# Decoder layer on eight cores: two high parts of cross query weights made earlier, and turned weights copied ahead of a high part

### What does this kernel compute?

```
x = x + attn(layernorm(x))            # 16 query heads, 4 key heads of 128, gated causal mask
x = x + cross(layernorm(x), context)  # 16 heads of 128, queries and keys RMS-normalised
x = x + moe(layernorm(x))             # 64 experts of width 64, the top 8, and one shared expert

cross: q = rmsnorm(x @ Wq) ; k = rmsnorm(ctx @ Wk) ; v = ctx @ Wv
       out = softmax(q k^T / sqrt(128)) v @ Wo
```

### What was edited?

Three engine lists are reordered; the work is the same. ScalarE makes the high part of `cwq` 0 ahead of `exp(2)` instead of behind `exp(4)`, and that of `cwq` 1 behind `exp(4)` instead of behind `exp(6)`. GpSimd makes their low parts behind `item_norm(1)` and `item_norm(2)` instead of behind `item_norm(2)` and `item_norm(3)`. At the turn, ScalarE copies the second half of the turned weights (`weights_out(1)`) ahead of `gate_up_high(3)`.

```diff
 gpsimd:
-item_norm(1), normalise(3), normalise(4), item_norm(2), low("cwq", 0), normalise(5), norm(2), normalise(6), item_norm(3), low("cwq", 1), normalise(7), ...
+item_norm(1), low("cwq", 0), normalise(3), normalise(4), item_norm(2), low("cwq", 1), normalise(5), norm(2), normalise(6), item_norm(3), normalise(7), ...
 scalar:
-exp(2), job("fold", 2), o_hi(0), squares(1), p_hi(1), job("fold", 3), exp(3), o_hi(1), turned(0), p_hi(2), squares(2), job("fold", 4)
-exp(4), high(("cwq", 0)), job("fold", 5), o_hi(2), p_hi(3), job("fold", 6), exp(5), o_hi(3), p_hi(4), turned(1), exp(6), high(("cwq", 1)), squares(3), turned(2), o_hi(4)
+high(("cwq", 0)), exp(2), job("fold", 2), o_hi(0), squares(1), p_hi(1), job("fold", 3), exp(3), o_hi(1), turned(0), p_hi(2), squares(2), job("fold", 4)
+exp(4), high(("cwq", 1)), job("fold", 5), o_hi(2), p_hi(3), job("fold", 6), exp(5), o_hi(3), p_hi(4), turned(1), exp(6), squares(3), turned(2), o_hi(4)
...
-... route_exp(1), silu_table(), silu(0), gate_up_high(3)
-weights_out(1), table_out(), down_high(2), ...
+... route_exp(1), silu_table(), silu(0), weights_out(1)
+gate_up_high(3), table_out(), down_high(2), ...
```

More of the change, by code:

```diff
@@ L526, in _ @@
                 context_split(), low("wo", 2, [1]), low("wo", 3), key_gain(), normalise(0), low("cwk", 1), item_norm(0), normalise(1), normalise(2)
-                item_norm(1), normalise(3), normalise(4), item_norm(2), low("cwq", 0), normalise(5), norm(2), normalise(6), item_norm(3), low("cwq", 1), normalise(7), item_norm(4), item_norm(5), low("cwq", 2)
+                item_norm(1), low("cwq", 0), normalise(3), normalise(4), item_norm(2), low("cwq", 1), normalise(5), norm(2), normalise(6), item_norm(3), normalise(7), item_norm(4), item_norm(5), low("cwq", 2)
                 item_norm(6), low("cwq", 3), item_norm(7), norm(3), item_norm(8), normalise(8), item_norm(9), normalise(9), item_norm(10)
@@ L671, in _ @@
                 turned(15), p_hi(13), o_hi(12), p_hi(14), exp(15), o_hi(13), p_hi(15), o_hi(14), p_hi(16), o_hi(15), route_exp(0)
-                o_hi(16), job("rows3", 0), gate_up_high(2), down_high(1), weights_out(0), job("rows3", 1), route_exp(1), silu_table(), silu(0), gate_up_high(3)
-                weights_out(1), table_out(), down_high(2), down_high(3), silu(1), silu(2), gate_up_high(4), inner_high(0)
+                o_hi(16), job("rows3", 0), gate_up_high(2), down_high(1), weights_out(0), job("rows3", 1), route_exp(1), silu_table(), silu(0), weights_out(1)
+                gate_up_high(3), table_out(), down_high(2), down_high(3), silu(1), silu(2), gate_up_high(4), inner_high(0)
                 for i in range(LAG, DUOS - 1):
```

### What did one profiled run look like?

How to read it: one execution, slowest core, us unless ns; L and a number is a source line. 1 busy time by engine, 2 the same in 40 slices (tenths; PEclk the granted TensorE clock), 3 DMA queues, 4 the chain that set the end, 5 groups by cost and what they waited for, 6 DMA issues and landing times.

```text
span 201.6 us, 4075 instructions; the slowest of 8 cores (199.6 to 201.6 us)
## 1 busy us (share of the span) xinstructions
PE 193.2 (96%) x1450; PEld 179.2 (89%) x1450; DVE 148.7 (74%) x277; ACT 132.9 (66%) x312; POOL 106.9 (53%) x103
## 2 busy tenths in 40 slices
PE   7779999999998999999999999989999999999994
PEld 7578799999896888788899999989999999999993
DVE  2533779999988775878777877878786678888661
ACT  2368786889889756699699744586574666655530
POOL 3155747843287496564744323559655556777200
PEclk9999999999999999999999999999999999999999
DMA  5999996743300000610000099426999999610001
GB/s 134 242 325 334 339 333 189 218 163 118 137 2 0 3 0 0 252 78 0 0 0 3 9 278 325 174 68 171 237 335 373 272 215 287 147 47 10 2 3 52
DMA packets 11077, 29.61 MB, mean 147 GB/s; under 512 B 1264, under 2 KB 5424, under 8 KB 11056
## 3 DMA queue, kind: packets, MB, share of 16 engines
q1 hardware_dynamic: 10912, 29.21, 47.5%
q10 hardware_dynamic: 144, 0.13, 0.2%
HBM read 29.01 MB, written 0.33 MB: 146 GB/s over the span
## 4 chain that ended last, share of the span: by engine, by line
PE 84%; DMA 4%; DVE 4%; ACT 4%; issue 1%; SPq 1%; ACTq 0%; DVEq 0%
PE bank L119 21%; PE bank L121 20%; PE bank L120 20%; PE bank L1103 7%; DMA s_stage<-attn 4%; PE bank L1187 3%; PE bank L1117 3%; PE bank L1077 3%; PE bank L1039 1%; PE bank L1241 1%; ACT s_probs L581 1%; ACT L654 1%; DVE s_xn L710 1%; PE bank L978 1%; PE bank L1261 1%
## 5 line engine op out<-in xcount | busy, mean ns | idle before, releaser
L483 POOL TENSOR_TENSOR s_probs<-s_probs,s_rinv 128x512 f32<-128x512 f32 (+1 forms) x17 | 16.8, 990 | 20.2 <-DVE s_rinv L766 20.1
L489 POOL TENSOR_TENSOR s_item_rstd<-s_sums,s_neghalf 128x4 f32<-128x4 f32 x16 | 16.1, 1011 | 12.3 <-DVE s_sums L794 12.1
L644 ACT ACTIVATE s_silu<-bank 128x512 f32<-128x512 f32 x16 | 9.4, 596 | 19.1 <-PE bank L121 19.1
L119 PE MATMUL bank<-s_wdnH,s_innerL 128*128 128x256 f32 x64 | 18.2, 285 | 0.0
L120 PE MATMUL bank<-s_wdnL,s_innerH 128*128 128x256 f32 x64 | 18.1, 283 | 0.0
L121 PE MATMUL bank<-s_wdnH,s_innerH 128*128 128x256 f32 x64 | 18.1, 283 | 0.0
L848 DVE TENSOR_TENSOR s_act<-bank,s_silu 128x512 f32<-128x512 f32 x16 | 11.0, 688 | 9.2 <-PE bank L121 9.2
L860 DVE TENSOR_TENSOR bank<-s_act,s_shares 128x512 f32<-128x512 f32 x13 | 16.6, 1280 | 0.0
L495 POOL TENSOR_TENSOR s_wgu3L<-s_raw,s_wgu3H 128x512 fp32r<-128x512 f32 x8 | 11.1, 1409 | 7.8 <-ACT s_wgu3H L615 7.8
L841 DVE TENSOR_TENSOR s_wdnL<-s_raw,s_wdnH 128x512 fp32r<-128x512 f32 x16 | 13.7, 854 | 1.1 <-ACT s_wdnH L622 1.1
L495 POOL TENSOR_TENSOR s_wgu2L<-s_raw,s_wgu2H 128x512 fp32r<-128x512 f32 x8 | 11.0, 1401 | 4.5 <-ACT s_wgu2H L615 4.5
(11 more groups left out here) (252 smaller groups left out, 754.3 us busy)
## 6 DMA issues: line engine op xcount, KB each, us to landing
s_raw<-experts SPq DMA_DIRECT2D x16, 768.0 KB, 12.2
s_stage<-attn SPq DMA_DIRECT2D x16, 512.0 KB, 9.4
s_stage<-fold SPq DMA_DIRECT2D x8, 384.0 KB, 4.0
s_shares<-weight_table SPq DMA_DIRECT2D x8, 384.0 KB, 9.7
s_stage<-attn SPq DMA_DIRECT2D x2, 256.0 KB, 5.3
s_stage<-ctx SPq DMA_DIRECT2D x1, 256.0 KB, 8.0
s_raw<-shared SPq DMA_DIRECT2D x1, 256.0 KB, 10.4
s_shares<-weight_table SPq DMA_DIRECT2D x2, 128.0 KB, 3.0
```

The source lines that it names most:

```text
L119: nc.tensor.matmul(out, ll, rh, start=start, stop=False, skip_group_check=True)
L483: nc.gpsimd.tensor_tensor(probs, probs, unit_slot("rinv", u)[:, heads_of(i)].unsqueeze(2).to_broadcast(list(probs.shape)), ALU.mult).then_ ...
L489: nc.gpsimd.tensor_tensor(item_slot("item_rstd", r), item_slot("sums", r), s["neghalf"][:], ALU.pow).then_inc(sem["item_rstd_ready"], 1)
```

### How fast was the old version?

| | |
|---|---|
| time, median of 3 | 203.71 us (203.24 to 204.16) |
| the profiled execution | 203.37 us, span 201.6 us on the slowest core |
| TensorE matmul busy | 193.2 us (96%) |
| VectorE busy | 148.7 us (74%) |
| ScalarE busy | 132.9 us (66%) |
| GpSimd busy | 106.9 us (53%) |
| granted TensorE clock | full, all slices, all cores |
| chain that ended last | PE 84%; DMA 4%; DVE 4%; ACT 4%; issue 1% |

### What was expected?

It took TensorE as busy nearly throughout from 36 to 140 us, with 2.0 us of named waits. Gains of 0.58 at the turn and 0.95 - 0.5 = 0.45 sum to about 1.0, cut to 0.8: 202.9 us, range 202.1 to 204.0.

### Faster or slower?

Faster: a run takes 0.68% less time than it did.

The change makes the kernel faster: 201.63 us against 203.46 us, medians of 20 runs each, ratio 0.9932 with a 95% interval of 0.9912 to 0.9953. The profiled execution took 201.43 us, with a span of 199.7 us on its slowest core.

The account below looks back on a forecast made before the run.

Parts of the forecast that it names:

- The cost of the early high part: Near 39.6 us ScalarE is pushed back 0.95 us; VectorE's low part comes 0.85 us later, TensorE newly waits about 0.5 us.
- The gain in the attention: Second chunk's high part leaves ScalarE's chain to turned key and turned rows; up to 0.95 us of TensorE's waits comes back.
- The gain at the turn: Turn to the experts: copying the turned weights before the 1.05 us high part removes TensorE's 0.58 us wait before share matmuls.
- The allowance for other cores: Whole sum: other cores may keep less of the gain of about 1.0 us, so 0.8 us was forecast.
- The strongest way to a slower end: GpSimd's 2.5 us of low parts hold its turn at 50 us, early high part costs 1.5 us: 204.3 us; slower, chance 0.09.

### Why the prediction named the right waits and was too small in its sum

The main cause of the gain is TensorE's waiting removed in three places, each with a chain through ScalarE in front of it: 0.85 us before the last fold and 0.65 us before the turned rows (VectorE's normalised rows, turned by TensorE) in the attention, and 0.74 us before the first share matmuls at the turn to the experts. Against it stands a new loss of 0.77 us near 43 us. With 0.20 us more in the experts and under 0.1 us in the rest of the attention, that comes to the 1.73 us by which a typical core became shorter (166.88 to 165.15 us from its first fold to its end), and the time went from 203.46 to 201.63 us. All these are medians of the eight cores, taken from the start times of TensorE's instructions.

The forecast was a gain of 0.8 us: 0.95 in the attention less a new wait of 0.5, 0.58 at the turn, and 0.2 taken off for other cores. The attention gave 0.81 us net where 0.45 was forecast, the turn and the experts 0.94 where 0.58 was, and nothing had to be taken off. Another 0.25 us of the distance is the start of the sum, which was 203.71 us, the median of three executions, where 20 gave 203.46.

**The cost of the early high part: right in kind, too small, and one of its two waits missed.** The forecast was that 1.05 us of copying ahead of the third exponential pushes VectorE's low part of the first output back 0.85 us and makes TensorE wait about 0.5 us. That low part came 0.80 us later. TensorE lost 0.77 us in two waits, one for the low part of a fold (0.34 us of it) and one for the low part of the first output. The forecast had only the second. It also had ScalarE's idle time of 0.62 us near 43.6 us take up the rest; 0.48 us of it was still there, since it is a wait for TensorE, which came later itself. With the first chunk's high part made early and nothing else changed, the kernel took 204.24 us against 203.27: alone it is a loss.

**The gain in the attention: this step failed, by a term left out.** The forecast was at most 0.95 us, as ScalarE's chain to the turned key and the turned rows gets that much shorter. It gave 1.50 us. What was missed was a row of VectorE on the same chain: the normalised rows took 1.29 us on core 4, and the other four of that form about 0.41. GpSimd's subtraction for the second chunk had begun 0.14 us earlier, and its first half took 1.28 us; the rows ended 0.15 us after it. When GpSimd alone was made to wait until those rows were made, with everything else as before, the rows took 0.41 us, the turned rows came 0.59 us earlier, and the kernel took 202.67 us against 203.27 (ratio 0.9965). The change removes that overlap, but not by the part that looks made for it: with GpSimd's list put back to the old order, the kernel was as fast as with the change (201.50 us against 203.27), since the shorter ScalarE chain brings the rows in ahead of the low part. In the change the overlap is worth about 0.5 us of the 1.50, an estimate: the rows are 0.89 us shorter, and the fold's low part behind them ends 0.37 us (core 4: 64.16 to 64.53) before TensorE comes to the turned rows.

The Trainium skill, SBUF — State Buffer, section Who interferes with whom, says that VectorE and GpSimd share one pair of ports into SBUF, that a `tensor_scalar` may use both of VectorE's pairs, and that whoever issues first holds the shared pair for the whole instruction while the other blocks. The trace of before agrees that the rows were held up: they took 1.29 us and ended behind GpSimd's 1.28 us instruction, though by only 0.15 us, less than the 0.41 us that they take alone. The runs show that the overlap is the cause; which port it is they don't show.

**The gain at the turn: right, and too small.** The forecast was that the wait of 0.58 us for the turned weights goes, since ScalarE can copy them before a high part of 1.05 us instead of behind it. With this move alone the kernel took 202.20 us against 203.27 (ratio 0.9955). TensorE's step from turning the weights to the share matmuls shrank by 0.74 us and the stretch to the end by 0.17 to 0.20. The named idle time was too small a measure: it counts from the modelled end of the last matmul, 0.28 us after its start, while matmuls of that form start every 0.12 us. The wait is thus 0.58 + 0.28 - 0.12 = 0.74 us, which is what came back. The same holds for the two in the attention, named 0.69 and 0.41 us, where the starts of the instructions moved together by 0.85 and 0.57. In the experts, the first and the second pair of share matmuls each took 0.1 us less (0.51 and 0.50 us before, 0.40 after, core 4). Before, the second pair stood close behind its input: VectorE's copy of the last rows began at 135.07 us and took 0.41, and the pair began at 135.53; after, the copy is over at 132.72 and the pair begins at 132.99.

**The allowance for other cores: wrong.** 0.2 us was taken off since other cores might keep less. All eight show the same waits gone.

**The strongest way to a slower end did not come about.** It was that GpSimd's 2.5 us of low parts hold a normalisation at 50 us. On core 3, GpSimd makes them from 46.25 to 48.77 us, and then still waits 0.19 us for VectorE before it normalises. The sum given for this end, 2 us lost against 1.5 gained on 203.71, comes to 204.2 us and not to the 204.3 that was named.

### What carries over to other kernels?

Where an engine list is tight, a wait of TensorE is better sized from start to start of its instructions than from the idle time shown, which begins at a modelled end and here hid 0.16 us of 0.74 in one wait. When a chain is to be shortened, look at each row on it against the other rows of its form: a row that takes three times as long (1.29 against 0.41 us) is a gain of its own, and moving anything upstream may make it vanish or appear. A move that costs time alone can still stand in a pair that pays, so measure the halves as well as the whole. Here the second chunk's move was not run without the first's, so it is open how much of the pair's gain needs the first.

### What did the runs show of the hardware that was not expected?

- The 128x256 `tensor_scalar` of VectorE from SBUF to SBUF took 1.29 us when it began 0.14 us after a GpSimd subtraction of 128x512, and 0.40 us when it began 0.23 us after GpSimd's power on 128x4 (62.93 us, 1.02 us long in the profile, whose spans on GpSimd are rough). So a GpSimd row that spans the same stretch need not mean that VectorE is held up. The Trainium skill's page SBUF — State Buffer, section Who interferes with whom, has the later of the two block for the whole instruction; for the subtraction the trace shows VectorE held for most of it, for the small power it does not, and there the measurement decides.
- The same operation with its input in PSUM took 0.55 us (125.0 us on core 4, before), against 0.41 us from SBUF.
- VectorE's low part of a fold, which reads one input from PSUM, took 0.68 us while GpSimd's second half of the same subtraction ran (65.43 us on core 4), as it did with GpSimd on other work (63.48 us after).
- The turn's part is worth nearly the same with and without the attention's: by the start times of TensorE's instructions 0.91 us when it is made alone, 0.94 us within the change.
